# Keys projected first in the prologue, and the last batch's close ahead of the first expert blocks

**Trace summary.** The page is one execution under the profiler, slowest core; times in us unless marked ns, Lnnn a source line. Parts: engine busy times, 40 slices in busy tenths (PEclk is TensorE's granted clock), DMA queues, the critical chain, the costliest instruction groups (busy, mean ns, idle before and its releaser), DMA issues.

```text
span 388.3 us, 5288 instructions
## 1 busy us (share of the span) xinstructions
PE 321.5 (83%) x1422; PEld 220.4 (57%) x1423; DVE 228.6 (59%) x498; ACT 194.6 (50%) x362; POOL 161.1 (41%) x140
## 2 busy tenths in 40 slices
PE   3466786698997989989899946897699999999980
PEld 1254444374554656665464525644378888888870
DVE  4644664368547573657455654664258878777740
ACT  1635454646584756646336461522155666666510
POOL 5104145015422762414131316172635777777641
PEclk9956699889999999999999975999679999999996
DMA  6434626980067038020407305213403323333220
GB/s 227 180 76 133 231 98 191 380 323 1 0 237 238 2 96 249 22 56 29 121 0 113 93 1 149 83 42 41 122 29 96 90 83 82 99 107 96 82 70 0
DMA packets 32874, 42.35 MB, mean 109 GB/s; under 512 B 6953, under 2 KB 24493, under 8 KB 32852
## 3 DMA queue, kind: packets, MB, share of 16 engines
q1 hardware_dynamic: 26676, 30.13, 25.0%
q0 software_dynamic: 4560, 11.16, 10.4%
q10 hardware_dynamic: 1616, 0.80, 0.7%
HBM read 33.19 MB, written 11.90 MB: 116 GB/s over the span
## 4 chain that ended last, share of the span: by engine, by line
PE 65%; DVE 10%; ACT 9%; issue 7%; DMA 5%; POOL 1%; POOLq 0%; SPq 0%; ACTq 0%; DVEq 0%
PE bank L1539 14%; PE bank L1564 11%; PE bank L1473 10%; PE bank L1287 7%; DVE neg_max L985 3%; PE bank L1361 3%; PE bank L1460 3%; PE bank L1461 3%; PE bank L1557 3%; PE bank L1571 2%; DMA wr<-L_ffn_router_w_dram 2%; PE bank L1320 2%; PE bank L1411 2%; ACT qa L740 2%; DVE qb L979 2%
## 5 line engine op out<-in xcount | busy, mean ns | idle before, releaser
L1473 PE MATMUL bank<-prob,va 128*65 128x512 f32 x128 | 67.9, 614 | 6.4 <-ACT prob L842 6.4
L1460 PE MATMUL bank<-qa,ka 128*128 128x512 f32 x64 | 51.9, 810 | 2.4 <-DVE qb L979 2.4
L985 DVE TENSOR_REDUCE neg_max<-bank 128x1 f32<-128x512 f32 x64 | 41.4, 685 | 16.2 <-PE bank L1361 15.9
L842 ACT ACTIVATE prob<-bank 128x512 f32<-128x512 f32 x64 | 37.8, 592 | 21.3 <-PE bank L1461 21.0
L1564 PE MATMUL bank<-w_down,o_row 128*128 x184 | 45.7, 393 | 2.9 <-ACT o_row L674 2.9
L613 POOL DMA_INDIRECT out_dram<-mod_a,idx x23 | 35.7, 1553 | 24.1 <-DVE mod_a L1170 18.5
L1564 PEld LDWEIGHTS bank<-w_down,o_row 128*128 128x128 f32 x184 | 35.5, 196 | 9.5 <-issue 3.9
L669 ACT ACTIVATE prob<-bank 128x512 f32<-128x512 f32 x23 | 13.7, 596 | 50.9 <-PE bank L1539 41.2
L598 POOL DMA_INDIRECT va<-h_d,idx x23 | 22.5, 978 | 35.2 <-DMA idx<-slots_d 15.9
L740 ACT ACTIVATE qa<-bank 64x512 fp32r<-64x512 f32 x32 | 18.9, 592 | 33.0 <-PE bank L1287 32.5
L1361 PE MATMUL bank<-ka,qa 128*128 128x512 f32 x64 | 23.4, 432 | 10.4 <-DVE ka L997 7.5
(11 more groups left out here) (214 smaller groups left out, 754.0 us busy)
## 6 DMA issues: line engine op xcount, KB each, us to landing
w_gate<-L_ffn_gate_w_dram SPq DMA_DIRECT2D x8, 512.0 KB, 8.0
w_up<-L_ffn_up_w_dram SPq DMA_DIRECT2D x8, 512.0 KB, 8.7
w_down<-L_ffn_down_w_dram SPq DMA_DIRECT2D x8, 512.0 KB, 8.1
xh_d<-w_down SPq DMA_DIRECT2D x4, 512.0 KB, 7.0
x<-xh_d SPq DMA_DIRECT2D x4, 512.0 KB, 5.3
res_d<-mod_d SPq DMA_DIRECT2D x1, 2048.0 KB
res_d<-x SPq DMA_DIRECT2D x4, 512.0 KB, 5.5
h_d<-crow SPq DMA_DIRECT2D x4, 512.0 KB, 3.3
```

What stands on the lines that cost most here:

```text
L842: A(prob[:, s % 2, :], ST[s % 2][:, :], ACT.Exp, scale=SCALE).then_inc(exped, 1)
L985: V.tensor_reduce(neg_max[:, i:i + 1], X[2 + i % 2][:, :], AX.X, ALU.max, negate=True).then_inc(prep_dve.sem, 1)
L1460: T.matmul(ST[s % 2][:, :], ka[b % 2][:, hh // HPG, c], qa[b % 2][:, hh, :], start=True, stop=False)
L1473: T.matmul(O[hh % 2][0:DH + 1, :], va[b % 2][:, t, hh // HPG, :], prob[:, s % 2, :], start=(t == 0), stop=(t == TPB - 1)).then_inc(pved, 1)
```

**Starting point.**

| | before |
|---|---|
| median of 3 runs | 391.76 us |
| profiled execution's own time | 390.06 us |
| its span | 388.3 us |
| mean granted TensorE clock | 0.92 |
| TensorE busy | 321.5 us (83%) |
| VectorE busy | 228.6 us (59%) |
| ScalarE busy | 194.6 us (50%) |
| GpSimd busy | 161.1 us (41%) |
| chain that ended last | PE 65%, DVE 10%, ACT 9%, issue 7%, DMA 5% |

**Task.**

```python
# x: (4, 512, 256); 4 heads of 64, 2 key groups; 8 experts of width 512
mod = (silu(c) @ wmod).reshape(4, 6, 1, -1)
sa, ca, ga, sb, cb, gb = (mod[:, j] for j in range(6))
ga = (2 * (ga >= 0) - 1) * maximum(abs(ga), 0.25)      # gb likewise
h = layernorm(x) * (1 + ca) + sa
# attention of h: RMS norm with two scales, q/k/v, softmax, @ Wo.T, plus h itself
x = x + ga * attention(h)
h = layernorm(x) * (1 + cb) + sb
# router argmax picks one expert per token; silu(h @ gate) * (h @ up) @ down of that expert
x = x + gb * ffn(h)
```

**Patch.** In the prologue k is projected before q0; q1 and two of the maxima move behind the start of attention. Each query projection's VectorE part (the low halves) becomes a step of its own, ql0 and ql1. The key copies kb are made from ka, after the first two heads' query copies. VectorE makes nss after the first rows are shifted, and the gates after the low parts of batch 0's transposed rows. ScalarE squares the rows before it copies the weights. Batch 1 gets buffers of its own (in w_down) for x, h and its modulation row, loaded early, and its layer norm is done in the prologue; the loads of the w_down experts that lie there move to batch 2. At the end, ScalarE, VectorE, GpSimd and TensorE each take the close of batch 3 (copy, division, output projection, layer norm, transposes, router, slots) ahead of, or further ahead among, the first blocks' work.

The orders and buffers:

```diff
+            x_second, h_second = late(E - 4), late(E - 5)
+            x_of = lambda p: x_second if p == 1 else x
+            h_of = lambda p: h_second if p == 1 else h
+            mod_second = late(E - 6)
...
-            in_order = (["t0", "t1", "q0", "k", "max0", "max1", "q1", "max2", "max3", "v", "max4", "max5", "maxt0"]
-                        + ["max6", "max7", "max8", "max9", "maxt1", "max10", "max11", "max12", "max13", "maxt2",
-                           "max14", "max15", "maxt3"])
+            in_order = (["t0", "t1", "k", "q0", "max0", "max1", "ql0", "v", "max2", "max3", "maxt0"]
+                        + ["max4", "max5", "max6", "max7", "q1", "maxt1", "max8", "max9", "ql1", "max10", "max11", "maxt2",
+                           "max12", "max13", "max14", "max15", "maxt3"])
...
-            usual = [2, 1, 1, 0, 0, 3, 2, 2, 2, 2, 3, 2, 3, 2, 1, 0]
+            usual = [2, 1, 1, 0, 0, 3, 3, 3, 2, 2, 3, 2, 3, 2, 1, 0]
             PREP = [deal(later + [(1, step) for step in in_order],
-                         [2, 3, 2, 3, 2, 1, 3, 3, 3, 4, 3, 3, 4, 2, 1, 0])]
+                         [2, 4, 2, 3, 3, 3, 3, 3, 4, 3, 4, 3, 2, 3, 2, 1])]
...
-            first_row = dict(norm=0, square=4, rms=5, scale=5)
+            first_row = dict(square=2, rms=3, scale=3)
```

The DMA issues of SyncE:

```diff
+                sp.dma_start(x_second, xrows(x_rows, 1)).then_inc(second_loaded, 16)
...
+                sp.dma_start(mod_second[:, 0:3, :].rearrange("p r d -> p (r d)"),
+                             mod_d[1:2, 0:3 * D].partition_broadcast(P)).then_inc(mod_second_loaded, 16)
                 load_row(0)
...
-                batches = [[(1, e) for e in range(2, 8)], [(2, e) for e in range(E - 3)], [], []]
+                batches = [[(1, e) for e in range(2, 8)], [(2, e) for e in range(E - 6)], [], []]
                 for b in range(B):
                     if b + 2 == B:
-                        sp.wait_ge(xh_stored, 16 * B)
+                        for p in range(1, B):
+                            sp.wait_ge(xh_stored[p], 16)
+                        for e in (E - 4, E - 5, E - 6):
+                            load_weights(sp, 2, e)
```

GpSimd:

```diff
-                row_xh(0)
                 row_rstd(1)
                 row_h(1)
+                row_xh(0)
                 row_nrm(1)
...
                 pool.wait_ge(h2_stored, 16 * (B - 1))
+                close_rstd(B - 1)
                 gather(0)
                 gather(1)
...
                 gather(2)
-                close_rstd(B - 1)
                 gather(3)
+                close_slots(B - 1)
                 gather(4)
                 scatter(0)
                 gather_residual(2)
-                close_slots(B - 1)
```

ScalarE:

```diff
+                    if g == 0:
+                        wait(act, prep_act, "ka1", p)
+                        for j in range(GROUPS):
+                            A(kb[p % 2][0:DH, j, :], ka[p % 2][0:DH, j, :].bitcast(f32), ACT.Copy).then_inc(prep_act.sem, 1)
...
                     for g in range(GROUPS):
-                        for dst in (ka, kb):
-                            A(dst[p % 2][0:DH, g, :], X[1][g * DH:(g + 1) * DH, :], ACT.Copy).then_inc(prep_act.sem, 1)
+                        A(ka[p % 2][0:DH, g, :], X[1][g * DH:(g + 1) * DH, :], ACT.Copy).then_inc(prep_act.sem, 1)
...
                 row_norm(0)
+                for t in range(TPB):
+                    if t % 2 == 0:
+                        act.wait_ge(first_h, t // 2 + 1)
+                    A(rows[:, t, :], h[:, t, :], ACT.Square, accum_out=ssq[:, t:t + 1]).then_inc(row_act.sem, 1)
                 act.wait_ge(setup_dve.sem, setup_dve.after("nss", 0))
...
+                prep_k(0)
                 prep_q(0, 0)
-                prep_k(0)
-                prep_q(0, 1)
+                row_norm(1)
                 prep_v(0)
...
-                    if (b, s) == (B - 1, STEPS - 2):
-                        early_split((0, "gate"))
...
                 beside(B - 1, STEPS - 1)
+                early_split((0, "gate"))
                 early_split((0, "up"))
+                evacuate_o(B - 1, 1)
+                early_split((1, "gate"))
+                early_split((1, "up"))
                 A(sg[0:1, 0:1], ident[0:1, 0:1], ACT.Silu)
-                early_split((1, "gate"))
-                evacuate_o(B - 1, 1)
-                early_split((1, "up"))
+                close_norm(B - 1)
                 rows_hi(0, 0)
+                close_t(B - 1)
+                rows_hi(1, 1)
                 silu(0)
-                rows_hi(1, 1)
-                close_norm(B - 1)
+                close_lg(B - 1)
+                silu(1)
                 evacuate_a(0)
-                silu(1)
-                close_t(B - 1)
                 rows_full(2)
-                close_lg(B - 1)
```

VectorE:

```diff
-                dve.wait_ge(small_loaded, 48)
-                V.tensor_tensor(nss[:, :], nsc[:, :], ssc[:, :], ALU.mult).then_inc(setup_dve.sem, 1)
-
                 dve.wait_ge(setup_pe.sem, setup_pe.after("mod0", 0))
...
+                dve.wait_ge(small_loaded, 48)
+                V.tensor_tensor(nss[:, :], nsc[:, :], ssc[:, :], ALU.mult).then_inc(setup_dve.sem, 1)
+                row_rms(0)
                 dve.wait_ge(setup_act.sem, setup_act.after("w1", 0))
...
-                row_rms(0)
                 dve.wait_ge(setup_pe.sem, setup_pe.after("mod", 0))
...
                 for step_ in in_order[:before_attention]:
                     prep(0, step_)
-                row_stats(1)
-                row_nmr(1)
+                    if step_ == "t1":
+                        gates()
+                    if step_ == "k":
+                        row_stats(1)
+                    if step_ == "max1":
+                        row_nmr(1)
...
+                norm(B - 1, HEADS - 1)
                 early_split((0, "gate"))
                 early_split((0, "up"))
-                norm(B - 1, HEADS - 1)
-                early_split((1, "gate"))
                 c = B - 1
                 close_x1(c, 0)
-                rows_lo(0, 0)
                 close_x1(c, 1)
                 close_stats(c)
-                rows_lo(1, 1)
-                product(0)
+                early_split((1, "gate"))
                 close_nmr(c)
                 early_split((1, "up"))
                 close_half_h2(c, 0)
                 close_half_h2(c, 1)
+                rows_lo(0, 0)
+                rows_lo(1, 1)
+                product(0)
+                close_route(c)
+                close_slot(c)
                 product(1)
+                other_counts()
+                other_tiles()
                 wait(dve, row_pool, "xh", B - 1)
                 output(0, 0, 0)
-                close_route(c)
-                close_slot(c)
-                other_counts()
-                other_tiles()
```

TensorE:

```diff
-                        wait(pe, prep_act, "k_hi", b)
+                        wait(pe, prep_act, "kb1", b)
...
+                close_wo(c, 1, 1)
                 transpose_rows(0, 0, 0)
-                close_wo(c, 1, 1)
+                close_t(c)
                 gate(0, 0)
                 transpose_rows(0, 1, 1)
+                close_logits(c)
                 up(0, 0)
+                close_lgt(c)
                 gate(1, 1)
+                close_prefix(c)
+                count(c)
                 transpose_a(0)
                 up(1, 1)
-                close_t(c)
                 transpose_rows(1, 0, 2)
                 down(0, e_pe[0])
-                close_logits(c)
+                full_gate(2)
                 transpose_a(1)
-                close_lgt(c)
-                full_gate(2)
-                close_prefix(c)
-                count(c)
```

More of the change, by code:

```diff
@@ L103, in build @@
             mod_a = sa_("mod_a", [P, 3, D], f32)
+            mod_second = late(E - 6)
+            moda_of = lambda p: mod_second if p == 1 else mod_a
             mod_c = sa_("mod_c", [P, 3, D], f32)
@@ L220, in build @@
                                                              sem("modc_loaded"), sem("x1_loaded"))
-            xh_stored, x1_stored, h2_stored = sem("xh_stored"), sem("x1_stored"), sem("h2_stored")
+            xh_stored, x1_stored, h2_stored = [sem(f"xh_stored{j}") for j in range(B)], sem("x1_stored"), sem("h2_stored")
             gb_stored = sem("gb_stored")
+            second_loaded, mod_second_loaded = sem("second_loaded"), sem("mod_second_loaded")
             slots_filled, slots_written = sem("slots_filled"), sem("slots_written")
@@ L283, in build @@
             ROUTE[B - 1].append((B - 2, 9))
[L284 to L287, removed]
+            prep_pe = Stage("prep_pe", [step for step in in_order if step[:2] != "ql"])
+            prep_act = Stage("prep_act", ["t0", "t1", "ka0", "ka1", "k_hi", "q0", "q0_again", "q1", "q1_again", "kb0", "kb1", "v",
+                                          "q2", "q2_again", "q3", "q3_again"])
+            parts = {"q0": [], "q1": [], "ql0": ["q0", "q1"], "ql1": ["q2", "q3"], "k": ["k0", "k1"], "v": []}
```

(108 more changed lines are left out.)

**Outcome.** The kernel now needs 3.9% less time.

The changed kernel takes 376.18 us (median of 4 runs, 375.57 to 378.04); the kernel before, run beside it, 392.65 us (4 runs, 390.05 to 395.99). The ratio is 0.961 with a 95% interval of 0.9542 to 0.9677: faster by 3.9%. Medians and ranges here count every execution, while ratios leave out the slow ones, those over 1.5% above the fastest of their kernel.

The account below looks back on a forecast made before the run. A serial chain was taken to set the prologue's pace, and TensorE's wait for the sixth block's rows with the low clock to cost the tail; 391.8 - 5.5 (prologue, net) - 1 (end) = 385.3 us, range 379.5 to 390.5.

Parts of the forecast that it names:

- the first score 8 us earlier: Prologue: reordered VectorE work, a later second query projection and two moved maxima start the first score matmul 8 us earlier.
- 2.5 us given back: First attention batch: the moved projection and maxima cost about 2.5 us there, leaving 5.5 us net of the prologue.
- The gates, told as 2.06 us: Prologue: TensorE stands 2.06 us before the first projection while VectorE works on the gates; moving them removes that.
- the step that failed: End: rstd before the first gather starts the first split product 4 us later, mostly replacing idle time at the sixth block.
- The term of 1 us: End: the net gain counted in the sum for the new order there, 1 us.
- The way to be slower: First batch pays back all 8 us of the prologue and late first gathers cost the tail 4 us net: 396 us.
- The start of the sum: Time of the kernel before, 391.8 us, from which the predicted gains were subtracted.

**Why the prediction was wrong.**

**The main cause.** The kernel is faster mostly because attention begins 9.75 us earlier, its first score matmul at 35.21 instead of 44.96 us, of which 7.5 us are left when attention ends; with the prologue's part alone the kernel took 381.57 us, 2.5% less than the kernel before (ratio 0.9748, 0.9632 to 0.9864). The rest comes from the end, where TensorE no longer waits for the rows of the sixth block, the first block that holds tokens of batch 3: with both parts the kernel takes 376.18 us. By the traces of before and after the end is worth 6.2 us, and 4.0 of these are a low clock behind that wait, which doesn't follow it in every execution.

**The prologue: the mechanism was right, the size a little short.** The prediction had the first score 8 us earlier and 2.5 us given back, 5.5 net. Measured: 9.75 earlier, 2.3 given back, 7.5 net. VectorE shifted the first rows at 11.15 us instead of 12.91, the first projection started 3.0 us earlier, and the chain to the first score no longer held the second query projection (2.56 us) and the first query copies ahead of the keys' low parts. The gates, told as 2.06 us, are part of that: with them put back the first score came 2.1 us later and the time was 378.4 us. How the rest divides among the other moves was not tried.

That 2.3 us agrees with 2.5 is luck. The giving back was placed in the first batch; there VectorE, said to have little slack, was busy for 31.97 of 54.04 us before the change, and the lead even grew, to 10.55 us, and it was in the second batch that it fell, to 7.97. The granted clock is part of both: in the first batch it was 0.89 before and 0.97 after, in the second 1.00 and 0.97. Which of the reordered steps in the second batch costs the rest was not tried.

**The end: the step that failed.** The prediction said that putting rstd (the 1 us instruction on GpSimd from which batch 3's last layer norm takes its scale) in front of the first gather makes the first split product, the first of the expert blocks' work, start about 4 us later, and that this mostly replaces TensorE's 3.70 us of idle time at the sixth block, leaving 1 us. Its first half came out: counted from the last exponential of attention, the product starts after 21.0 us instead of 17.1. The term of 1 us did not: the end won 6.2 us. From that product to the work right behind the wait TensorE took 30.10 us instead of 36.28, 6.2 less for the 3.95 lost by the later start. From there to the loop over the remaining blocks it took 7.67 us instead of 11.71, the same 27 matmul records at a clock of 1.00 instead of 0.56: another 4.0 us. So 2.2 us of the 6.2 come up to the wait, and 4.0 behind it. The prediction had read the low clock (3.75 us for a group that takes 1.97), but its sum gave nothing for losing it together with the wait.

The wait goes because two arrivals cross. The sixth block's rows hang on batch 3's slots, about 15 us from the first scatter of slots to the gather of the rows in both kernels. That scatter moved 4.7 us forward against the end of attention; TensorE, starting later, came to the block 1.5 us later than it had come before. So the rows, for which TensorE had waited 3.7 us, are there in time, and with the wait the low clock behind it is gone. The prediction set the later start against the idle time, and left out that the rows come earlier at the same time.

How much the end is worth depends on that clock. In the kernel before with only half a layer norm moved forward in its second batch, TensorE waited 3.02 us at the sixth block, the clock stayed at 1.00 behind it, and from the last exponential to the end it took 162.6 us, against 167.5 in the trace of before and 161.2 in after. Against such an execution the full change gains 1.4 us at the end, close to the predicted 1, and the new end alone, with 162.7 us there, gains nothing; against the trace of before that one gained 4.8 us. In which share of its executions the kernel before pays the low clock there was not measured.

That the gain needs GpSimd's order was shown by undoing each move there. With the slots behind the fifth gather, the first scatter and a residual gather the kernel took 383.48 us, with 6.02 us of waiting at the sixth block. With rstd behind the third gather it took 384.41 us: the first gather left 1.8 us earlier, but everything behind rstd came 5.7 to 6.1 us later. The place of rstd that the prediction booked as the cost of the change is one of the two moves that the gain needs; with either undone the kernel was no faster than with the prologue's part alone, 381.57 us in the same set of runs. Whether GpSimd's two moves are enough without the new order of the other engines was not tried.

**The way to be slower.** The prediction's strongest way to a slower kernel had the first batch paying the 8 us back and the end losing 4. Neither came: the lead was 10.55 us after the first batch, and the end won.

**The start of the sum.** I took 391.8 us with the terms of one trace, whose execution took 390.06. The medians differ by 16.5 us, the traces by 13.7. In the kernel before with only the new end, a wait of 2.48 us in the second batch, in unchanged code, was followed by a clock of 0.69 and 15.84 us for what took 11.25 at 1.00; that is one way in which executions of the same instructions differ. Shortening that wait to 1.47 us in the kernel before gave 384.72 against 387.83 us, with the spread still at 6.3 us and a ratio of 0.9932 (0.9866 to 0.9997), so it is one source at most. The clock behind the wait at the sixth block, worth 4.0 us between two traces, is another. How much of the 2.7 us between medians and traces either makes was not settled.

**What to carry to other kernels.**

Where a wait ends when data arrives, follow both arrivals, the data's and the engine's, since a reorder moves both: a later start can cost nothing if the data comes forward more. On an engine that serves many short requests in order, ask for each what hangs behind it; a 1 us instruction that releases the longest chain belongs in front of gathers that have time. And price a wait of TensorE with the clock behind it, as a range: behind a wait of 3.70 us in the kernel before the next products took 11.71 us, behind 4.40 us with the prologue's part alone 9.20, and behind 3.02 us in the kernel before with half a layer norm moved forward 7.66, as much as with no wait at all (7.67).

**What the runs showed of the hardware.**

The same wait of 2.48 us, in the same instructions, was followed by full clock in one execution and by low clock for some 10 us in another, where a 128-column matmul record took 0.41 us instead of 0.28. At the sixth block the length of the wait didn't order the cost either: the stretch behind it ran at a mean clock of 0.56 after 3.70 us, 0.83 after 4.40 us and 1.00 after 3.02 us. The kernel before ran from 385.05 to 398.56 us on one chip over two sets of runs; its executions at a mean granted clock of 0.934 had spans of 383.3 to 387.6 us, that at the lowest, 0.904, had 395.9. So the sets differ by more than the mean clock tells.

The Trainium skill, "TensorE: Matmul & The Clock Gate", section "Part 1: The HAM clock gate (the "warmup" mystery)", says that the throttled state is the default, that activity releases it, and that where the change falls differs from run to run of one kernel. The traces agree in that: 0.69 and 1.00 behind the same 2.48 us.

An indirect scatter whose result is loaded again, as the indices of a gather, is slow to come back. In after it is four scatters of about 1 us each, and then 10.9 us from the last one's issue (247.31) to the issue of the gather that hangs on it (258.23).
